# Weights issued by ScalarE, three fields gathered for whole tiles, one lookup group more

### What does this kernel compute?

```python
e = jnp.stack([tbl_0[ids[:, 0]], ..., tbl_38[ids[:, 38]]], axis=1)   # B x 39 x 16
x = e
for W in (W0, W1):                                                   # 128 x (39*39), 128 x (128*39)
    inter = (x[:, :, None, :] * e[:, None, :, :]).reshape(B, last * F, D)
    x = jnp.einsum('bid,hi->bhd', inter, W)
    outs.append(x.sum(axis=-1))
h = jnp.concatenate([outs[0], outs[1], dense_ctx], axis=1)
h = jnp.maximum(h @ W_top1 + b_top1, 0.0)
h = jnp.maximum(h @ W_top2 + b_top2, 0.0)
y = h @ W_top3
```

### What does the change do?

1. The eight pieces of W1 and the perceptron's weights are issued by ScalarE instead of SyncE: four pieces after the first store of looked-up rows, two after chunk 0, two after chunk 1, the perceptron's after chunk 3 and so ahead of the next store of looked-up rows (`store_small(1)`).
2. From tile 2 on (chunk 8), the three fields of the first gather are gathered for 128 batch rows at a time, three gathers per tile instead of one per chunk, and stored to the scratch by a transfer of their own; a row of ones is stored once. This is 18 gathers in place of 24.
3. Chunks 9 to 12 look up 12 small fields instead of 8: one group more, and four gathers less. Chunk 5 now holds two groups (8 and 9), and the groups of chunks 1 to 4 move in TensorE's order from after pair group 2 to after pair group 4.
4. Some stores of the first chunks change places with loads on SyncE's queue.

```diff
-LOOKED_UP = (SMALL, SMALL, SMALL // 2, SMALL)
+LOOKED_UP = (SMALL, SMALL, SMALL - GROUP, SMALL)
-AMID = {0: (4,), 1: (5,), 2: (6,), 3: (7,), 5: (8,), 6: (9,), 8: (10,), 9: (11, 12), 10: (13,)}
+AMID = {0: (4,), 1: (5,), 2: (6,), 3: (7,), 5: (8, 9), 6: (10,), 8: (11,), 9: (12, 13), 10: (14,)}
 LOOKED_UP_AT = ((2, 4), (4,))
-STORED_AFTER = {1: 2, 2: 2, 3: 2, 4: 3}
+STORED_AFTER = {1: 2, 3: 2, 4: 2, 5: 2}
-W1_AFTER = {0: range(0, 3), 1: range(3, 4), 2: range(4, 5), 3: range(5, 6), 4: range(6, 8)}
-MLP_AFTER = 5
+W1_FIRST = 4
+W1_AFTER = {0: range(4, 6), 1: range(6, 8)}
+MLP_AFTER = 3
...
+                    k, x = divmod(c - WHOLE_FROM, CHUNKS)
+                    sp.wait_ge(whole_gathered[k], 16 * LAST)
+                    sp.dma_start(scratch[c, 0:LAST * COLS].rearrange("(f b d) -> b f d", b=CB, d=WIDTH),
+                                 whole_emb[x * CB:(x + 1) * CB, k]).then_inc(stored[c % 2], 16)
+                    sp.wait_ge(*gathers_before[c])
+                    store_part(c, 1, gathers[c], CIRCLE_AT)
                     store_part(c, 1, 1 + AGAIN, AGAIN_AT)
...
+                if c >= WHOLE_FROM and c % CHUNKS == 0:
+                    k = (c - WHOLE_FROM) // CHUNKS
+                    for f in range(LAST):
+                        pool.indirect_dma_start(
+                            out=whole_emb[:, k, f, :], out_offset=None, in_=table,
+                            in_offset=bass.IndirectOffsetOnAxis(ap=whole_ids[:, k, f:f + 1], axis=0),
+                        ).then_inc(whole_gathered[k], 16)
+                for g in range(1 if c >= WHOLE_FROM else 0, gathers[c]):
...
             share_load()
             copy_dense(1)
             store_small(0)
+            for n in range(W1_FIRST):
+                load_w1(n)
...
                 copy_x1(c)
+                for n in W1_AFTER.get(c, ()):
+                    load_w1(n)
+                if c == MLP_AFTER:
+                    load_mlp()
...
-                    if g in LOOKED_UP_AT[c == 0][0:len(AMID.get(c, ()))]:
-                        small_group(AMID[c][LOOKED_UP_AT[c == 0].index(g)])
+                    if g in LOOKED_UP_AT[c <= EARLY][0:len(AMID.get(c, ()))]:
+                        small_group(AMID[c][LOOKED_UP_AT[c <= EARLY].index(g)])
```

More of the change, by code:

```diff
@@ L30 @@
 GATHERS = -(-FIELDS // PACK)
+WHOLE = 2
+WHOLE_TILES = TILES - WHOLE
+WHOLE_FROM = WHOLE * CHUNKS
+ID_COLS = ALL * GATHERS
 MEMBERS = 4
@@ L53 @@
 STORES = 2
+STORES_OF = [STORES + (c == 0 or c >= WHOLE_FROM) for c in range(ALL)]
 A, B, C, T = (0, 1, 4, 14), (0, 2, 9, 17), (0, 5, 16), 6
@@ L134, with build @@
 C_ALL = C_NUMBERS + sum(DEPTHS)
-def build(nc, ids, ids_small, first_rows, table, small, depth, consts, w0a, w0b, w0_squares, w1, dense, wt1, wtd, wtd_strips, b1, wt2, b2, wt3, out):
+def build(nc, ids, ids_small, first_rows, ones, table, small, depth, consts, w0a, w0b, w0_squares, w1, dense, wt1, wtd, wtd_strips, b1, wt2, b2, wt3, out):
     first_slot = [sum(depth[0:f]) for f in range(SMALL + 1)]
@@ L153, in build @@
         ids_scratch = nc.dram_tensor("ids_scratch", [SPANS, SMALL * P], F16).ap()
-        ids_sb = sb("ids_sb", [P, ALL, GATHERS], I32)
-        first_sb = sb("first_sb", [P, GATHERS], I32)
-        rows_sb = sb("rows_sb", [P, ALL, GATHERS], I32)
+        ids_all = sb("ids_all", [P, ID_COLS + WHOLE_TILES * LAST], I32)
+        first_sb = sb("first_sb", [P, GATHERS + LAST], I32)
+        whole_emb = sb("whole_emb", [P, WHOLE_TILES, LAST, WIDTH])
         consts_sb = sb("consts_sb", [P, C_ALL])
@@ L193, in build @@
         w0_other = pairs[:, 1, 0:2, :].rearrange("p a (b h) -> p (a b) h", h=H)[:, 0:GROUPS, :]
+        ids_sb = ids_all[:, 0:ID_COLS].rearrange("p (c g) -> p c g", g=GATHERS)
+        whole_ids = ids_all[:, ID_COLS:].rearrange("p (k f) -> p k f", f=LAST)
         gram_flat = gram[:].rearrange("p j b -> p (j b)")
@@ L236, in build @@
         first_gathered = sem("first_gathered")
+        whole_gathered = [sem(f"whole_gathered{x}") for x in range(WHOLE_TILES)]
+        ones_stored = sem("ones_stored")
         stored = [sem("stored0"), sem("stored1")]
@@ L270, in build @@
         gathers = {c: GATHERS if span_of(c) is None else GATHERS - LOOKED_UP[span_of(c)] // PACK for c in range(ALL)}
-        counted = {c: gathers[c] - (FIRST_PART if c == 0 else 0) for c in range(ALL)}
+        counted = {c: gathers[c] - (FIRST_PART if c == 0 else 1 if c >= WHOLE_FROM else 0) for c in range(ALL)}
         gathers_before = {c: (gathered[c % EMB_SLOTS], 16 * sum(counted[x] for x in range(c % EMB_SLOTS, c + 1, EMB_SLOTS)))
                           for c in range(ALL)}
-        stored_before = [(stored[c % 2], 16 * (STORES * (c // 2 + 1) + (c % 2 == 0))) for c in range(ALL)]
+        stored_before = [(stored[c % 2], 16 * sum(STORES_OF[c % 2:c + 1:2])) for c in range(ALL)]
         block = ctx.enter_context(nc.Block())
@@ L292, in wait_for_rows @@
                 eng.wait_ge(small_stored, 16 * CHUNKS * (h + 1))
+            if c == WHOLE_FROM:
+                eng.wait_ge(ones_stored, 16)
             if c >= SLOTS:
@@ L319, in store @@
                     store_part(c, FIRST_PART, gathers[c], FIRST_PART * PACK)
-                else:
+                elif c < WHOLE_FROM:
                     sp.wait_ge(*gathers_before[c])
                     store_part(c, 0, gathers[c], 0)
+                    store_part(c, 1, 1 + AGAIN, AGAIN_AT)
+                else:
+                    k, x = divmod(c - WHOLE_FROM, CHUNKS)
[4 more added lines that the diff above has]
+                    store_part(c, 1, gathers[c], CIRCLE_AT)
                     store_part(c, 1, 1 + AGAIN, AGAIN_AT)
@@ L338, in load_ids @@
                                      [[0, P], [1, LOOKED_UP[h] * P]])).then_inc(ids_back[h], 16)
[L340 to L348, removed]
+            for dst, src in ((ids_all[:], ids), (first_sb[:], first_rows)):
                 sp.dma_start(dst, src).then_inc(ids_loaded, 16)
@@ L378, in _ @@
                     load_ids(LOAD_IDS[c])
[L379 to L382, removed]
+                if c == EARLY:
+                    sp.dma_start(scratch[WHOLE_FROM:ALL, FILL * COLS:(FILL + 1) * COLS],
+                                 bass.AP(ones.tensor, 0, [[0, ALL - WHOLE_FROM], [1, COLS]])).then_inc(ones_stored, 16)
             sp.wait_ge(score_copied, TILES)
@@ L389, in add_first @@
             def add_first(lo, hi):
-                nc.gpsimd.tensor_tensor(rows_sb[:, lo:hi, :], ids_sb[:, lo:hi, :],
-                                        first_sb[:, None, :].to_broadcast([P, hi - lo, GATHERS]),
+                nc.gpsimd.tensor_tensor(ids_sb[:, lo:hi, :], ids_sb[:, lo:hi, :],
+                                        first_sb[:, None, 0:GATHERS].to_broadcast([P, hi - lo, GATHERS]),
                                         ALU.add).then_inc(rows_ready, 1)
@@ L399, in _ @@
                     pool.wait_ge(*stored_before[c - EMB_SLOTS])
-                for g in range(gathers[c]):
+                if c == EARLY:
+                    nc.gpsimd.tensor_tensor(whole_ids, whole_ids,
+                                            first_sb[:, None, GATHERS:].to_broadcast([P, WHOLE_TILES, LAST]),
+                                            ALU.add).then_inc(rows_ready, 1)
+                if c == WHOLE_FROM:
+                    pool.wait_ge(rows_ready, 3)
+                if c >= WHOLE_FROM and c % CHUNKS == 0:
[6 more added lines that the diff above has]
+                for g in range(1 if c >= WHOLE_FROM else 0, gathers[c]):
                     if g == 0 and c <= 1:
@@ L404, in _ @@
                         out=emb[:, e, g, :], out_offset=None, in_=table,
-                        in_offset=bass.IndirectOffsetOnAxis(ap=rows_sb[:, c, g:g + 1], axis=0),
+                        in_offset=bass.IndirectOffsetOnAxis(ap=ids_sb[:, c, g:g + 1], axis=0),
                     ).then_inc(first_gathered if c == 0 and g < FIRST_PART else gathered[e], 16)
@@ L443, in store_small, with load_w1, load_mlp @@
                                   small_emb[x * CB:(x + 1) * CB, h, skipped:SMALL, :]).then_inc(small_stored, 16)
+            def load_w1(n):
+                part = slice(n * FIELDS // W1_PIECES, (n + 1) * FIELDS // W1_PIECES)
+                act.dma_start(w1_sb[:, part, :], w1[:, part, :]).then_inc(w1_loaded, 16)
+            def load_mlp():
+                for dst, src in ((wt1_sb[:], wt1), (wt2_sb[:], wt2), (b2_sb[:], b2), (wt3_sb[:], wt3)):
+                    act.dma_start(dst, src).then_inc(mlp_loaded, 16)
             def copy_x1(c):
@@ L949 @@
     arrays = {
-        "ids": ids[:, gathered].reshape(ALL, CB, GATHERS, PACK).transpose(3, 1, 0, 2).reshape(P, ALL, GATHERS),
+        "ids": np.concatenate([ids[:, gathered].reshape(ALL, CB, GATHERS, PACK).transpose(3, 1, 0, 2).reshape(P, ID_COLS),
+                               ids[WHOLE * P:, CIRCLE:FIELDS].reshape(WHOLE_TILES, P, LAST).transpose(1, 0, 2).reshape(P, -1)],
+                              axis=1),
```

(6 more changed lines are left out.)

### Where does the old version spend its time?

One profiled execution on the slowest core, in us unless ns is written; L12 is line 12 of the kernel. 1 busy time (PEld: TensorE's weight loads), 2 busy tenths in 40 slices (PEclk: granted clock), 3 DMA queues, 4 the chain that ended last, 5 costly groups with the idle time before them and its releaser, 6 DMA issues.

```text
span 401.2 us, 10323 instructions
## 1 busy us (share of the span) xinstructions
PE 371.8 (93%) x4272; PEld 353.3 (88%) x4272; DVE 221.9 (55%) x409; ACT 90.4 (23%) x224; POOL 272.9 (68%) x270
## 2 busy tenths in 40 slices
PE   1749589999999999999999999999999999999987
PEld 1428479999999899999999999999999999999886
DVE  4967597717877877553557255543755252552300
ACT  6240003220232202230224022211322042203202
POOL 5777777777777777777777777777777777740000
PEclk9999759999999999999999999999999999999989
DMA  7367787668677772667777545545544545344000
GB/s 240 43 149 174 196 188 184 148 136 232 144 177 163 154 169 67 126 158 179 158 160 167 114 102 134 117 93 134 131 101 86 107 125 114 64 114 119 0 2 0
DMA packets 104077, 51.83 MB, mean 129 GB/s; under 512 B 73696, under 2 KB 86496, under 8 KB 104000
## 3 DMA queue, kind: packets, MB, share of 16 engines
q1 hardware_dynamic: 87772, 48.02, 47.7%
q0 software_dynamic: 8448, 2.18, 6.9%
q10 hardware_dynamic: 7812, 1.00, 1.6%
HBM read 47.20 MB, written 3.95 MB: 128 GB/s over the span
## 4 chain that ended last, share of the span: by engine, by line
PE 66%; SPq 15%; DMA 8%; POOL 4%; issue 3%; DVE 3%; ACT 0%; ACTq 0%; DVEq 0%
PE x_ps L730 32%; PE misc_ps L766 16%; SPq L286 9%; PE gram_ps L751 6%; POOL emb L403 4%; PE x_ps L738 4%; DMA scratch<-emb 3%; SPq L301 3%; PE misc_ps L782 3%; SPq L310 2%; DMA emb<-table_dram,rows_sb 2%; DVE hot L612 1%; PE misc_ps L775 1%; PE misc_ps L774 1%; DMA turn_in<-scratch 1%
## 5 line engine op out<-in xcount | busy, mean ns | idle before, releaser
L403 POOL DMA_INDIRECT emb<-table_dram,rows_sb x264 | 271.6, 1029 | 80.3 <-issue 79.7
L565 DVE TENSOR_TENSOR pairs<-items 127x512 f32<-127x512 f32 x224 | 141.7, 685 | 130.7 <-PE x_ps L738 69.3
L730 PE MATMUL x_ps<-w,pairs 127*128 127x128 f32 x1536 | 194.1, 284 | 10.0 <-DVE pairs L565 9.4
L730 PEld LDWEIGHTS x_ps<-w,pairs 127*128 127x128 f32 x1536 | 182.9, 197 | 13.2 <-issue 5.8
L766 PE MATMUL misc_ps<-gram,w_sb 128*128 128x128 f32 x624 | 72.8, 279 | 1.1 <-DVE gram L635 1.1
L766 PEld LDWEIGHTS misc_ps<-gram,w_sb 128*128 128x128 f32 x624 | 71.9, 196 | 1.3 <-issue 1.2
L459 ACT COPY gram<-gram_ps 128x320 f32<-128x320 f32 x126 | 45.5, 454 | 42.9 <-PE misc_ps L775 23.8
L449 ACT COPY x_sb<-x_ps 128x512 f32<-128x512 f32 x32 | 18.7, 584 | 148.5 <-PE x_ps L738 129.1
L612 DVE TENSOR_TENSOR hot<-ids_f,row_numbers 125x1280 bf16<-125x1280 f16 (+1 forms) x56 | 38.9, 754 | 0.3 <-DMA ids_f<-ids_scratch 0.3
L751 PE MATMUL gram_ps<-spread_e,x_sb 32*128 32x80 f32 x1024 | 36.3, 278 | 0.7 <-ACT x_sb L449 0.7
L751 PEld LDWEIGHTS gram_ps<-spread_e,x_sb 32*128 32x128 f32 x1024 | 31.5, 186 | 4.6 <-ACT x_sb L449 0.9
(11 more groups left out here) (42 smaller groups left out, 98.8 us busy)
## 6 DMA issues: line engine op xcount, KB each, us to landing
items<-scratch SPq DMA_DIRECT2D x158, 144.0 KB
items<-scratch SPq DMA_DIRECT2D x125, 72.0 KB
emb<-table_dram,rows_sb POOLq DMA_INDIRECT x264
turn_in<-scratch SPq DMA_DIRECT2D x128, 32.0 KB
w_sb<-w_dram SPq DMA_DIRECT2D x7, 320.0 KB
scratch<-emb SPq DMA_DIRECT2D x32, 40.0 KB
scratch<-emb SPq DMA_DIRECT2D x15, 80.0 KB
ids_f<-ids_scratch SPq DMA_DIRECT2D x2, 512.0 KB, 5.6
```

Source lines behind the costliest of these rows:

```text
L403: pool.indirect_dma_start(out=emb[:, e, g, :], out_offset=None, in_=table, in_offset=bass.IndirectOffsetOnAxis(ap=rows_sb[:, c, g:g + 1], ...
L565: last = nc.vector.tensor_tensor(by_block(pairs[0:QUADS, buf, at + x, :]), by_strip(items[0:QUADS, slot, FACTOR[n], :]), by_strip(items[0: ...
L730: mm = nc.tensor.matmul(x1_block(q), pairs[0:QUADS, c % 2, 1 + g, q * P:(q + 1) * P], w0[0:QUADS, g, :], start=(g == 0 and q % 2 == 0), st ...
```

### What were the times without the change?

| | before |
|---|---|
| median of 3 runs | 407.23 us (401.37 to 407.62) |
| profiled execution | 402.96 us, span 401.2 us |
| PE busy | 371.8 us, 93% |
| POOL busy | 272.9 us, 68%, 270 instructions |
| DVE busy | 221.9 us, 55% |
| ACT busy | 90.4 us, 23% |
| mean granted TensorE clock | 0.979 |

### Did it help?

Change in run time: +3.4%.

The changed kernel takes 417.48 us (median of 10 runs, 411.6 to 419.26) against 405.02 us for the kernel before in runs on the same chips (median of 10, 399.63 to 411.1). The ratio is 1.0337 with a 95% interval of 1.0265 to 1.0408: slower, with 12.5 us between the medians.

The account below looks back on a forecast made before the run. The prediction took TensorE to bound the kernel: 402.96 us, less 5 us won at the start, plus 7 us lost to chunk 5's stall, the added group and a later store, gave 405 us, range 396 to 413.

Parts of the forecast that it names:

- TensorE bounds the kernel, GpSimd's saved gathers are off the path: From chunk 1's end TensorE hardly waits; GpSimd's ten gathers fewer only keep the last chunks from coming late.
- A stall of about 5 us in chunk 5: Chunk 5: TensorE, done with pair group 4 near 100 us, waits about 5 us for group 9's one-hots.
- 2 us were taken off: Chunk 5's stall: reckoned 2 us shorter because SyncE's queue is rid of the perceptron's weights.
- The group's own matmuls: Chunk 5: the added lookup group costs 1.2 us.
- the 0.5 us for the later store of looked-up rows: The looked-up rows' store, now behind the perceptron's weights, costs about 0.5 us.
- the strongest way to slower: Chunk 5: the stall lets the clock fall as chunk 1's did, 7 us more, nothing won at the start, 416 us.
- 3 us were to be won because the weights leave SyncE's queue: Chunk 1: weights no longer ahead of its gather and store; 3 us from earlier start and shorter low-clock stretch.
- The 2 us to be won at the start: Chunk 1: with the group moved behind pair group 4, TensorE fills its wait for one-hots, about 2 us.

### Why was the prediction wrong?

**The main cause of the slowdown.** It is the wait that the second lookup group in chunk 5 put into TensorE's order, together with the clock that fell during it. VectorE builds the one-hots (0/1 matrices that TensorE multiplies with the small tables) of a chunk's second group after the next chunk's pairs, which ended at 111 us; TensorE was through with its work ahead of them at 106.6 us, waited 5.69 us, and then worked at half clock until about 122 us. With all the work kept and only those one-hots built ahead of chunk 6's pairs, the wait was 0.56 us and the kernel took 408.0 us instead of 417.5 us. With the group taken out it took 406.9 us, and the group alone, put on the kernel before, made that 2.3% slower. The second, smaller cause is the weights on ScalarE's queue: put on the kernel before by themselves they cost 4.4 us (408.0 against 403.6 us), and put back on SyncE in the changed kernel they gave back 5.3 us. The two parts alone cost 1.0% and 2.3% (within 0.6 and 1.1 points either way), together the 3.4% measured; with both taken out the rest of the change measured 402.7 against 403.6 us, a difference not clear of none.

- **TensorE bounds the kernel, GpSimd's saved gathers are off the path: right.** GpSimd's busy time fell by 9.5 us and nothing came of it.
- **A stall of about 5 us in chunk 5 for the second group's one-hots: right in place, and in size partly by luck** (5.69 us). The place was read from the time at which VectorE had built them before and the time at which TensorE would ask for them. In the size, 2 us were taken off because the one-hots were to come earlier with the perceptron's weights off SyncE's queue. They came 5.9 us later than before (111.35 against 105.48 us); the wait was short because TensorE came later still, at 106.6 us instead of the 100 us reckoned with. With the weights back on SyncE's queue it was 7.71 us. The group's own matmuls (1.2 us predicted) took 1.03 us at full clock; the 0.5 us for the later store of looked-up rows was not measured by itself.
- **The step that failed first: the stall was priced as idle time alone.** The sum had the clock's fall only as the strongest way to slower (7 us more, 416 us), although chunk 1 showed before the change that a wait of 3.86 us was followed by matmuls at half clock. It fell here too, and the same instructions took 11.6 us instead of 6.4 us: 5.1 us, nearly as much as the wait. (By the sum's own terms, 402.96 + 7 + 7, that way to slower comes to 417 us.) The Trainium skill's "TensorE: Matmul & The Clock Gate", section "What's actually happening", has two states of that clock, 1.2 and 2.4 GHz. The trace agrees: the granted clock reads 0.50 and 1.00 on either side of each change, with 2.06 us and 1.14 us for eight matmuls on the pairs.
- **The step that failed second, in sign: 3 us were to be won because the weights leave SyncE's queue.** SyncE's queue was not short of time to issue there: between 28 and 52 us its issues filled some 15 of 24 us in the kernel before, and in the rest it waited for gathers and stores to land. What the weights compete for is the DMA engines. Between 28 and 52 us, with the weights alone moved, ScalarE's queue took 32.1% of them instead of 7.2%, and SyncE's 40.6% instead of 65.8% (a part of this is the weights' own move). SyncE's waits for its stores to land rose from 20.6 to 27.5 us over the run; chunk 1 reached TensorE at 47.1 instead of 44.1 us, and the first second layer began at 92.2 instead of 85.0 us. Of these 7.2 us, 1.0 us is ScalarE's own time: it issued the perceptron's weights ahead of a copy that TensorE waited for. The Trainium skill's "DMA: Bandwidth & Descriptors", section "Issuing engines are not separate DMA queues", says that transfers started by different engines run on the same 16 DMA engines and interleave, and that another issuer saves only the time to issue. The trace agrees: the share of the two queues together was 73.0% and 72.7%.
- **The 2 us to be won at the start by moving the lookup groups of chunks 1 to 4 further back in TensorE's order: won at chunk 2, gone by the second layer.** With the new group and the weights' move taken out, chunk 2 began 3.4 us earlier than before (the moved stores may have a part in it), but the first second layer began at 85.2 us against 85.0 us, since chunks 2 to 4 then waited 1.8 us for their pairs, and VectorE, which makes them, stood 4.6 us in that stretch until its loads had landed.
- **The chances.** Neither gain of the sum reached the end (one turned into a loss), and the stall was priced at half of what it cost with the clock, so that the 405 us forecast (range 396 to 413) became 417.5 us. The path to 416 us was described, but its condition, a wait of some 5 us on TensorE, was in the likeliest case already; it should have carried the forecast.

### What carries over to other kernels?

Where TensorE is the bound, a forecast wait on it is to be priced with the work at half clock that may follow. In the three kernels with this wait, 5.69, 6.70 and 7.71 us of waiting were followed by 5.1, 5.2 and 2.6 us lost to the clock: a range to add, and no fixed multiple of the wait. A second batch of work hung into an engine's fixed order cost no wait where the consumer has something long in between (the kernel before had its only pair of groups in chunk 9, where the second layer of 8.7 us stands between the two), and next to none where the producer made it earlier (0.56 us). And moving transfers that are not yet needed to a freer queue did not make room for those that are: it sent them earlier into the same DMA engines, beside the transfers that the first chunks waited on.

### What did the runs show of the hardware that was not expected?

A longer wait was not followed by a longer stretch at half clock. After the wait of 5.69 us in chunk 5 TensorE worked at half clock for about 10 us, after one of 6.70 us (the added group alone) for about 11 us, and after one of 7.71 us (the weights back on SyncE's queue) for about 5 us. What sets it stays open.

The last second layer, 78 matmuls after the same short waits (0.68 and 1.1 us), took 8.95 us in five of the eight profiles and 10.53 to 10.57 us in three; in the kernel before the granted clock read 0.82 and 0.75 from 380 to 388 us. The three with the dip had no long wait in chunk 5; of the five without it three had one and two had not. What sets it stays open; it is 1.6 us of spread.

The five kernels with gathers for whole tiles began chunk 0 at 31.6 to 33.1 us, the three without at 30.8 to 30.9 us. The cause was not tried; the remainder of the change does not cost that much in the end (402.7 against 403.6 us).
